# Expert pieces sorted by token class, and the read-back of the token rows begun while pieces still run

### What does this kernel compute?

```python
x = x + conv(_ln_c(x), ...)          # spiking attention, 8 heads, over 4 time steps
t = x.reshape(tokens); t = t + ffn(_ln_t(t), Wg, W1, b1, W2, b2)

def ffn(xt, ...):                    # 8 experts, the best two for each token
    gate = softmax(xt @ Wg); topv, topi = top_k(gate, 2)
    topv = topv / (sum(topv) + 1e-6)
    for e in range(8):
        ye = gelu(xt @ W1[e] + b1[e]) @ W2[e] + b2[e]     # 128 -> 512 -> 128
        out += ye * scores[:, e]
```

### What was edited?

The last 33 pieces are laid out in three classes by token: first what is left of the rows of tiles 0 to 29, expert after expert, then what came with tiles 30 to 41, then the rest. A piece count by which each class is done is known beforehand (37, 49 and 56 pieces). With it:

- SP no longer reads all seven groups back at the end. After the fetch of piece 43 and the landing of the first 37 pieces it gathers groups 0 to 2; after the fetch of piece 51 it stores group 0 and gathers group 3; after piece 53 it stores group 1; after the last fetch and the landing of 49 pieces it gathers group 4, stores 2, gathers 5, stores 3 and 4. Only group 6 is gathered after the last piece, in a part of four tiles and one of three. The groups share three buffers.
- DVE adds the first expert's rows of groups 0 to 5 in its steps 42 to 49 and 52 to 55, four or three tiles a step (`weigh_first`). Pool, not ACT, weighs the second expert's rows and adds them, also in place of DVE (`weigh_second`: a multiply and an add), behind its sends of the same piece numbers. Group 6 is done by ACT and DVE as before.
- The exponents are taken by ACT behind piece 30, and the shares by DVE in step 32.
- There are eight send buffers (`OUTS`), so `set_target` of piece j waits for the landing of piece j - 8.
- DVE's add of the bias and ACT's gelu use the expert number that was read from the table earlier in the step, in place of a second read.

```diff
+    OUTS = 8
+    FINISHED = [GATE_CUTS[EARLY_GATES], GATE_CUTS[7]]
+    CLASSES = len(FINISHED) + 1
+    SEGS = CLASSES * E
+    finished_after = [cut + E * (ROWS - 1) // ROWS for cut in FINISHED]
+    WEIGH_AT = {42: (0, 0, 4), 43: (0, 4, R), 44: (1, 0, 4), 45: (1, 4, R), 46: (2, 0, 4), 47: (2, 4, R),
+                48: (3, 0, 4), 49: (3, 4, R), 52: (4, 0, 4), 53: (4, 4, R), 54: (5, 0, 4), 55: (5, 4, R)}
+    GATHER_FROM = finished_after[0] + 6
+    SCORES_AT = 32
...
         def _(sp):
...
             for j in range(EARLY, PIECES):
                 fetch(j)
-            for b in range(DEEP):
-                sp.wait_ge(rows_sent[b], 16 * HALVES * (PIECES // DEEP))
-            sp.wait_ge(down_done, PIECES + AHEAD)
-            for g in range(G):
-                sp.dma_start(shares[g], by_token_v[:, R * g:R * g + R]).then_inc(shares_in[g], 16)
...
+                if j == GATHER_FROM:
+                    sent(finished_after[0])
+                    for g in range(3):
+                        gather(g)
+                elif j == GATHER_FROM + 8:
+                    store(0)
+                    gather(3)
+                elif j == GATHER_FROM + 10:
+                    store(1)
+            sent(finished_after[1])
+            gather(4)
+            store(2)
+            gather(5)
...
         def _(pool):
...
+            def weigh_second(g, r0, r1):
+                pool.wait_ge(first_weighed, 2 * g + (2 if r0 else 1))
+                second = shares[g][:, r0:r1, 1, :]
+                rows = X[:, R * g + r0:R * g + r1, :]
+                weights = score[:, R * g + r0:R * g + r1, 1:2].to_broadcast([128, r1 - r0, C])
+                m = steps.mark(pool.tensor_tensor(second, second, weights, ALU.mult))
+                steps.wait(m)
+                pool.tensor_tensor(rows, rows, second, ALU.add).then_inc(out_ready, 1)
             for j in range(max(STEP_AT.values()), PIECES):
                 send(j)
+                if j in WEIGH_AT:
+                    weigh_second(*WEIGH_AT[j])
...
         def _(act):
...
+                elif j == SCORES_AT - 2:
+                    gate_exponents()
...
         def _(v):
...
+                if j >= OUTS:
+                    v.wait_ge(rows_sent[j % OUTS], 16 * HALVES * (j // OUTS))
...
+            def segment_sums():
...
+                chain(v.tensor_tensor(seg_tally, seg_upto[:], seg[:, 1].unsqueeze(1).to_broadcast([128, SEGS, SEGS]),
+                                      ALU.mult))
...
+                chain(v.tensor_reduce(seg[:, 2], seg_tally, AX.X, ALU.add))
+            along = lambda a: a.unsqueeze(1).to_broadcast([128, LATER, SEGS])
+            def segments_passed():
+                chain(v.tensor_tensor(later_passed[:, 0], piece_no[:, 0:LATER].unsqueeze(2)
+                                      .to_broadcast([128, LATER, SEGS]), along(seg[:, 2]), ALU.is_ge))
...
+            def weigh_first(g, r0, r1):
+                v.wait_ge(shares_in[g], 16)
+                for r in range(r0, r1):
+                    n = R * g + r
+                    m = v.scalar_tensor_tensor(X[:, n, :], shares[g][:, r, 0, :], score[:, n, 0:1], X[:, n, :],
+                                               ALU.mult, ALU.add)
...
+                elif k == SCORES_AT:
+                    gate_shares()
+                elif k in WEIGH_AT:
+                    weigh_first(*WEIGH_AT[k])
```

More of the change, by code:

```diff
@@ L75, in metaformer_block @@
     DEEP = 4
-    assert PIECES % DEEP == 0
+    OUTS = 8
+    assert PIECES % DEEP == 0 and PIECES % OUTS == 0
     EARLY_GATES = 4
@@ L283, in metaformer_block @@
         y_rows = nc.dram_tensor("y_rows", (BLOCKS * YROWS, C), F16, kind="Internal").ap()
[L285 to L288, removed]
+        share_bufs = [spare_h[:, i * 2 * W:(i + 1) * 2 * W] for i in range(2)] + [spare[:, 0:2 * W]]
+        shares = [share_bufs[g % 3].rearrange("p (n k c) -> p n k c", k=2, c=C) for g in range(G)]
         by_expert = nc.dram_tensor("by_expert", (E * CAP + ROWS, PAYLOAD), F32, kind="Internal").ap()
@@ L441, in _, with sent, gather, store @@
             scattered_until(GATES)
+            def sent(pieces):
+                for b in range(OUTS):
+                    n = len(range(b, pieces, OUTS))
+                    sp.wait_ge(rows_sent[b], 16 * HALVES * n)
+            def gather(g):
+                if g >= 3:
+                    sp.wait_ge(out_ready, 2 * (g - 2))
+                sp.dma_start(shares[g], by_token_v[:, R * g:R * g + R]).then_inc(shares_in[g], 16)
+            def store(g):
+                sp.wait_ge(out_ready, 2 * g + 2)
+                sp.dma_start(out_v[:, R * g:R * g + R, :], X[:, R * g:R * g + R, :]).then_inc(stored, 16)
@@ new lines, in _ @@
+            store(4)
+            sent(PIECES)
+            sp.wait_ge(out_ready, 2 * (LAST - 2))
+            n = R * LAST + LAST_CUT
+            sp.dma_start(shares[LAST][:, 0:LAST_CUT], by_token_v[:, R * LAST:n]).then_inc(shares_in[LAST], 16)
+            sp.dma_start(shares[LAST][:, LAST_CUT:R], by_token_v[:, n:TILES]).then_inc(last_in, 16)
+            store(5)
+            sp.wait_ge(last_ready, 1)
+            sp.dma_start(out_v[:, R * LAST:n, :], X[:, R * LAST:n, :]).then_inc(stored, 16)
@@ L692, in _ @@
                                   pad_rows[:]).then_inc(padded, 16)
-            gate_exponents()
             act.wait_ge(shares_ready, 1)
[L696 to L700, removed]
+            for part, (r0, r1) in enumerate(((0, LAST_CUT), (LAST_CUT, R))):
+                act.wait_ge(last_in if part else shares_in[LAST], 16)
+                for r in range(r0, r1):
+                    n = R * LAST + r
+                    m = nc.scalar.activation(shares[LAST][:, r, 1, :], shares[LAST][:, r, 1, :], ACT.Copy,
                                              scale=score[:, n, 1:2])
@@ new lines, in later_starts @@
+            def later_starts():
+                chain(v.tensor_tensor(later_passed[:, 1], later_passed[:, 0], along(seg[:, 3]), ALU.mult))
+                chain(v.tensor_reduce(piece_f[:, 1, later], later_passed[:, 1], AX.X, ALU.add))
+                chain(v.scalar_tensor_tensor(piece_f[:, 1, later], piece_no[:, 0:LATER], float(ROWS),
+                                             piece_f[:, 1, later], ALU.mult, ALU.add))
+                chain(v.tensor_scalar(piece_f[:, 1, later], piece_f[:, 1, later], seg_start[:, 0:1], None, ALU.add))
+                v.tensor_scalar(piece_start[:, later], piece_f[:, 1, later], float(E * CAP), None,
@@ L1106, in later_starts @@
                                 ALU.min).then_inc(pieces_ready, 1)
                 v.wait_ge(pieces_ready, 2)
+            def weigh_first(g, r0, r1):
+                v.wait_ge(shares_in[g], 16)
+                for r in range(r0, r1):
+                    n = R * g + r
+                    m = v.scalar_tensor_tensor(X[:, n, :], shares[g][:, r, 0, :], score[:, n, 0:1], X[:, n, :],
+                                               ALU.mult, ALU.add)
+                    if r < r1 - 1:
+                        do(m)
+                steps.wait(steps.count)
+                m.then_inc(first_weighed, 1)
```

151 lines of the change are left out of this document (94 added, 57 removed).

### What does the profiler show before the change?

How to read it: one execution, slowest core, us unless ns; L and a number is a source line. 1 busy time by engine, 2 the same in 40 slices (tenths; PEclk the granted TensorE clock), 3 DMA queues, 4 the chain that set the end, 5 groups by cost and what they waited for, 6 DMA issues and landing times. The chain is left out here.

```text
span 507.9 us, 9844 instructions
## 1 busy us (share of the span) xinstructions
PE 343.0 (68%) x2634; PEld 287.7 (57%) x2634; DVE 387.2 (76%) x1404; ACT 293.1 (58%) x688; POOL 214.9 (42%) x233
## 2 busy tenths in 40 slices
PE   2666868556575365532587886689999999999100
PEld 2343535334443143322477776689999999999000
DVE  5588797999879989999788873666666666665196
ACT  3467575666564765544486663356666666667083
POOL 3000000047272057461766777545565555556300
PEclk9976565867557777655599999799999999999755
DMA  6911010112121113343422233322222222221399
GB/s 166 295 33 17 17 18 16 18 38 66 29 63 39 17 41 105 89 106 83 106 69 71 79 103 114 96 64 80 75 76 76 65 73 76 63 73 36 116 349 302
DMA packets 62198, 43.37 MB, mean 85 GB/s; under 512 B 29105, under 2 KB 56793, under 8 KB 62144
## 3 DMA queue, kind: packets, MB, share of 16 engines
q1 hardware_dynamic: 53696, 28.85, 21.8%
q0 software_dynamic: 6720, 12.97, 8.4%
q10 hardware_dynamic: 1728, 0.94, 0.6%
HBM read 22.09 MB, written 19.91 MB: 83 GB/s over the span
## 5 line engine op out<-in xcount | busy, mean ns | idle before, releaser
L519 POOL DMA_INDIRECT by_expert<-XG,place x98 | 98.1, 1001 | 184.8 <-DVE place L904 157.1
L504 POOL DMA_INDIRECT by_token<-osp,target x112 | 112.0, 1000 | 75.1 <-issue 74.8
L1386 PE MATMUL PS<-w_now,hid 128*128 128x128 f32 x896 | 109.1, 275 | 0.0
L1386 PEld LDWEIGHTS PS<-w_now,hid 128*128 128x128 f32 x896 | 105.1, 193 | 0.0
L629 ACT ACTIVATE hid<-PS,b1c 128x256 f32<-128x256 f32 x224 | 88.3, 475 | 23.4 <-PE PS L1375 20.1
L1373 PE MATMUL PS<-rows_high,w_high 128*128 128x256 f32 x224 | 69.5, 310 | 11.4 <-DVE rows_low L1005 10.2
L638 ACT ACTIVATE w_now<-W_s 128x512 f32 x56 | 35.4, 632 | 54.2 <-PE PS L1386 53.1
L1374 PE MATMUL PS<-rows_low,w_high 128*128 128x256 f32 x224 | 64.6, 288 | 0.0
L1375 PE MATMUL PS<-rows_high,w_low 128*128 128x256 f32 x224 | 64.5, 288 | 0.0
L1243 PE MATMUL PS<-xT,wT 128*128 128x392 f32 x96 | 61.0, 767 | 0.7 <-ACT xT L574 0.7
L1021 DVE TENSOR_TENSOR osp<-PS,b2b 128x256 f32<-128x256 f32 x56 | 23.7, 424 | 38.5 <-PE PS L1386 38.5
(11 more groups left out here) (178 smaller groups left out, 566.3 us busy)
## 6 DMA issues: line engine op xcount, KB each, us to landing
rows_in<-by_expert SPq DMA_DIRECT2D x56, 130.0 KB, 2.1
X<-in_x SPq DMA_DIRECT2D x7, 448.0 KB, 6.2
out<-X SPq DMA_DIRECT2D x7, 448.0 KB, 6.1
xT<-by_token SPq DMA_DIRECT2D x3, 896.0 KB, 7.5
xT<-in_L_ffn_W SPq DMA_DIRECT2D x4, 512.0 KB
by_token<-osp,target POOLq DMA_INDIRECT x112
H_all<-by_token SPq DMA_DIRECT2D x2, 896.0 KB, 11.5
W_s<-by_token SPq DMA_DIRECT2D x2, 896.0 KB, 11.4
```

Source lines behind the costliest of these rows:

```text
L504: pool.indirect_dma_start(by_token, bass.IndirectOffsetOnAxis(ap=target[b][:, a:a + 1], axis=0), rows_out[b][:, a, :], None, bounds_check= ...
L519: pool.indirect_dma_start(by_expert, bass.IndirectOffsetOnAxis(ap=place[g % SENDING][:, k, r:r + 1], axis=0), XG[g % SENDING][:, r, :], No ...
L1386: m = pe.matmul(PS[:, down_bank(j), a * 128:a * 128 + 128], hid[b % 2][:, hb, a * 128:a * 128 + 128], w2_now[b % 2][:, hb * C:hb * C + C], ...
```

### How fast was the old version?

| what | value |
|---|---|
| median of 3 runs | 510.55 us (510.22 to 513.09) |
| the profiled execution | 509.81 us, span 507.9 us from the first to the last instruction |
| PE, DVE, ACT, Pool busy, share of the span | 68%, 76%, 58%, 42% |
| chain that ended last, by engine | PE 28%, DVE 5%, DMA 2% |
| DMA moved | 43.37 MB, mean 85 GB/s |

### Did it help?

The edit saved 0.93% of the run time.

The changed kernel takes 506.86 us in the median of 8 runs (505.41 to 508.32) against 511.98 us (509.78 to 513.09, 8 runs) of the kernel before on the same chip: ratio 0.9907, 95% interval 0.9882 to 0.9932. It is faster by about 0.9%, inside the forecast range and 4 us above the forecast of 502.7. The profiled execution took 506.46 us with a span of 504.7, so the span is 3.2 us shorter where 7.8 were forecast. The medians are 5.1 us apart: the profiled execution of the kernel before (509.81) was one of its quickest, 2.2 under its median, that of the changed kernel 0.4 under its own.

The account below looks back on a forecast made before the run. Two regimes bound the kernel: pieces at PE's pace, then 31.0 us of read-back at DMA's pace. 507.9 - 21.0 - 6.0 + 2.6 + 16.6 = 500.1 of span, 502.7 us measured against 510.55; range 489 to 512.

Parts of the forecast that it names:

- Step 1: Tail: one group is left of the 31.0 us of read-back and takes 10.0; 21.0 us gained.
- Step 2: Class-table steps: waits for send buffers and PE's slow start go (-9.8), the wider table costs +3.8; net -6.0 us.
- Step 3: Mid-stream: ACT's exponents and DVE's shares, before hidden behind Pool's last sends, reach PE; +2.6 us, bounds 0 to 5.4.
- Step 4: From piece 42: Pool weighs between its sends and becomes the bound; +16.6 us, bounds +4 to +26.
- DVE's delays lie inside Pool's lateness: From step 42: Pool is the bound, so DVE's 2 to 4 us over twelve steps are not added.
- such gaps: Pool from piece 42 to 55: it was to run without a gap; gaps there would show the prediction wrong.
- a PE that waits at the turn of piece 44: Before step 44: PE standing still for the fetch behind three gathers would show the prediction wrong; margin under 1 us.
- Quick Pool: Rival, Pool's weighing: 0.53 us an instruction, DVE's weighed adds decide, +4; 490 us as measured; chance 0.24.
- Late fetches: Rival, fetch of piece 44: gathers hold it back and PE stands still, about +6, 508.7 us; chance 0.14.
- DVE and Pool shut each other out: Rival, late stage: each Pool instruction also waits for a whole `w_low`, 1.84 us for 512 columns; 517.6 us, slower; chance 0.12.

Follow-up runs that it names:

- Pool only sending: The changed kernel with Pool's multiplies and adds left out, so the second expert's rows of groups 0 to 5 are not added: 492.86 us, ratio 0.9634.
- The spread table: The changed kernel with the class table's wide instructions one or two a step in steps 10 to 18, with no wait behind them: 498.66 us, ratio 0.9742.
- Pool's memsets: The changed kernel with Pool's multiply and add of each part replaced by four memsets as wide, which read nothing: 510.37 us, ratio 0.9971.
- all three: The changed kernel with ACT multiplying and Pool only adding, class table over steps 10 to 18, shares over steps 32 to 36: 490.16 us, ratio 0.9575.

### Why was the prediction right, and where its sum was off?

The sign and the order of size were right, and the decisive term was the one named: Pool's weighing gives back most of what the short tail brings. The gain came out at 3.2 us of span, 5.1 by the medians, in place of 7.8. The prediction set its line between faster and same at about 1%; the measured 0.9% lies just short of it, in the part to which it gave 0.25. By the terms, from single profiled spans:

| term | forecast | measured | from |
|---|---|---|---|
| 1. tail, from the last gather's issue | -21.0 | -20.4 | 31.0 to 10.6 |
| 2. buffers, to step 15 | -9.8 | -9.7 | before with eight buffers |
| 2. class table, to step 15 | +3.8 | +3.6 | same, against the changed kernel |
| 2. class table, steps 15 to 17 | none | +1.4 | PE's lower clock |
| 3. exponents, shares | +2.6 | +2.7, and 0.6 at piece 44's fetch | steps 17 to send 42 |
| 4. Pool's chain | +16.6 | +17.2 | 63.0 less 45.8 |
| work ahead of step 10 | none | +1.3 | 301.41 less 300.08 |

**Step 1** was right. The first part lands 4.6 us after its issue, not 4.1, and the end comes 10.6 us after the issue, not 10.0.

**Step 2** was right to step 15 and then missed something. It said that DVE sets the pace in these steps and all of its extra time counts. It did not ask what PE does meanwhile: PE was busy in 19.75 of the 24.30 us of steps 10 to 14, was granted 0.79 of full speed behind them, and so DVE waited 3.17 us for it when the table was done. With Pool only sending, PE pauses there in the same way, but at clock 1.00 DVE waits 1.62 us and the 1.4 are not there. The clock fell in five of the six profiled executions that share these steps; why not in the sixth, no run shows. The spread table shows the size of what was there to be had: 7.2 us less, with the clock at 1.00 throughout.

**Step 3** was right in its parts: 1.15 us of ACT's table (1.1 forecast) and the shares' step (1.5 forecast, 1.7 gained by spreading).

**Step 4** came to its sum, with offsetting errors inside. The multiply of 512 columns takes 1.07 us and the add 1.26 to 1.43 where I took 1.16 for both; a part costs 2.34 or 1.88 us beyond a plain gap, so 23.4 in place of 23.9. The sends stretch by 1.3 us in place of 2.5. What the step had wrong is the sentence that DVE's delays lie inside Pool's lateness: without DVE's adds Pool has no gaps and the time is 2.6 us shorter. The chain in the changed kernel holds 2.7 us of gaps, the longest at 450.71, where Pool waits for a step whose copy (1.69 us) and low weights (1.14) ran beside its own instructions. The prediction named such gaps, and a PE that waits at the turn of piece 44, as signs of being wrong; both are there, but small. One of its other signs failed: the last send was to end 10 to 14 us later than PE's last product would let it. It ends 8.6 us behind that product, 4.4 before, so only 4.2 later. PE itself is late, since it waits for DVE's low rows.

**The rivals.** Quick Pool falls: even the add of 384 columns takes 0.99 us or more. Late fetches are there at 0.6 us, not 6. That DVE and Pool shut each other out is true in kind and far from the price that would have turned the sign: 2.34 a part of four tiles, not 3.8. The runs show the mechanism: DVE's low weights last longer by a whole add of Pool when the two meet (1.76 in place of 0.68, beside an add of 1.01), are unchanged beside Pool's memsets (0.678), and unchanged when Pool's add is put behind them (0.68). The Trainium skill ("SBUF — State Buffer", section Who interferes with whom) says that an instruction of DVE with two SBUF inputs contends with one of GpSimd that reads SBUF, but not with one that only writes, and that the second is fully blocked; these runs agree in all three points.

Of the parts, then, only the buffers pay at once. The tail's 20 us are used up by Pool's 17, the table's 5 and the scores' 3; they become a gain when table and shares are spread and Pool does half of its work.

### What carries over to other kernels?

When work leaves the end of a kernel, cost it where it lands on the engine's own queue: here 20 us off the tail cost 17 on Pool's queue of sends. Take a bundle of edits apart before keeping it; the smallest one (send buffers) beat the whole. Put table-making one wide instruction a step into steps that have idle time, and let Pool read SBUF only where DVE is not in an instruction with two SBUF inputs on which PE waits. DVE's copy of one input was not spared here either: on average it took 0.69 us in the changed kernel, 0.50 beside memsets, 0.43 in the kernel before.

### What did the hardware show that was not expected?

- On Pool, the multiply by a broadcast score is cheaper than the plain add of the same width: 1.07 against 1.26 to 1.43 us for 512 columns, 0.85 against 0.99 to 1.09 for 384. Whether it is the product or the broadcast that is cheaper, no run separates.
- A send behind a Pool instruction whose end Pool waits for starts 0.92 us later (the memsets); behind one whose end it does not wait for, 0.15 (the adds).
- PE's granted clock fell to 0.5 for some 3 us behind step 15 in the changed kernel and stayed at 1.00 with Pool only sending, with the same instructions and PE busy in 6.57 of 8.30 us in both.
- DVE's low weights beside Pool's add: 1.74 to 1.76 us, in every second step from 426 to 446 us with all three, at the same place of the step. That the blocked step keeps the two engines in the same phase is likely, but was not tested. DVE's low rows, which read one of their two inputs from PSUM, stay at 0.41 us.
- The start of step 10 lay between 300.46 and 303.05 us in the changed kernel and in the eight variants of it whose edits all come later, so single spans differ by up to 2.6 us for no reason of the edit.
